# A graph network's edge pass: the eighth tile of seven groups in eight as feature columns on TensorE

## The edit

In the edge pass seven of eight groups (all but slot 7 of the ring, and not the last group) gather seven tiles. For the eighth, ScalarE (80) and VectorE (48, as 16 before and 32 after the message addition) copy columns of h into `edge_cols`, four groups ahead, and TensorE adds `edge_cols` times the source half of W1 to the expanded tile in `ps_e`. The addition and the main relu then cover seven tiles, and ScalarE takes the relu of the eighth straight from `ps_e`. Since h must stay in `acc`, the message sums move to the space of `x_sb` and `t_sb`: x is stored to HBM during the second convolution and loaded by chunks for the output; its bias is added per chunk.

```diff
+VALUES = 16
+EDGE_DVE, EDGE_FIRST = 48, VALUES
+EDGE_AHEAD = 4
+FULL_SLOT = SLOTS - 1
...
+    def has_columns(p, g, s):
+
+        return not (p == "edge" and s == FULL_SLOT) and not (isinstance(g, int) and g >= G - 1)
...
+        def copy_edge_columns(eng, copy, g, s, first, end, copied=None):
+
+            if not has_columns("edge", g, s):
+                return
+            half = index_half("edge", s)
+            eng.wait_ge(col_idx_loaded[half % 2], (half // 2 + uses(g, s, SLOTS)) * 16 + 16)
+            if not (isinstance(g, int) and g < COL_BUFS):
+                eng.wait_ge(expanded, g - COL_BUFS + 3)
+            eng.sem_inc(any_turn, 1)
+            out = edge_cols[:, s % COL_BUFS, :].bitcast(U8)
+            for e in range(first, end, VALUES):
+                row = edge_idx[0:1, half % 2, s % HALF, e:min(e + VALUES, end)]
+                for j, node in enumerate(load_addresses(eng, row, H_BASE)):
+                    last = copy(out[:, 4 * (e + j):4 * (e + j) + 4], h_bytes[:, bass.ds(node, 4)])
+            if copied is not None:
+                last.then_inc(copied, 2 if s + 1 == FULL_SLOT else 1)
...
 @block.vector
             def add_messages(g, s):
-                k, n = s % 2, tiles(g)
+                k, n = s % 2, pool_tiles("edge", g, s)
...
-            dve.wait_ge(rows_ready["edge"], CHUNKS)
-            dve.tensor_tensor(x_sb[:, :, :], x_sb[:, :, :],
-                              eb2_bc[:, :].unsqueeze(1).to_broadcast([P, NB, D]), ALU.add).then_inc(x_biased, 1)
+            for g in range(2, EDGE_AHEAD):
+                edge_columns(g, g)
...
                 add_window("edge", g, s, H)
                 if two_ahead:
                     make_onehot("edge", g + 2, s % 2)
+                later = (g + EDGE_AHEAD, (s + EDGE_AHEAD) % SLOTS)
+                has_later = not isinstance(g, int) or g + EDGE_AHEAD < G
+                if has_later:
+                    copy_edge_columns(dve, take_column, *later, 0, EDGE_FIRST)
+                if two_ahead:
                     add_messages(g + 2, (s + 2) % SLOTS)
+                if has_later:
+                    copy_edge_columns(dve, take_column, *later, EDGE_FIRST, EDGE_DVE, cols_by_dve)
...
 @block.scalar
+            act.wait_ge(h_copied, CHUNKS + 2)
+            for g in range(2):
+                edge_columns(g, g)
             act.sem_inc(acc_started["edge"], 2)
+            act.wait_ge(x_stored, 16 * CHUNKS)
             for c in range(CHUNKS):
                 act.wait_ge(self_ready, c + 1)
-                act.activation(acc[:, c * CN:(c + 1) * CN], ps_z[:, c % 2, :], ACT.Relu,
+                act.activation(messages[:, c * CN:(c + 1) * CN], ps_z[:, c % 2, :], ACT.Relu,
                                bias=eb1_col[:, 0:1]).then_inc(acc_started["edge"], 1)
+            for g in range(2, EDGE_AHEAD):
+                edge_columns(g, g)
 
             def relu_messages(g, s):
+                k, n = s % 2, pool_tiles("edge", g, s)
                 act.wait_ge(messages_added, g + 2)
-                rows = hidden[:, s % 2, 0:tiles(g), :]
+                if has_columns("edge", g, s):
+                    act.activation(hidden[:, k, COL_TILE, :], ps_e[:, k, COL_TILE * H:], ACT.Relu)
+                rows = hidden[:, k, 0:n, :]
                 act.activation(rows, rows, ACT.Relu).then_inc(hidden_ready, 1)
+                if not isinstance(g, int) or g + EDGE_AHEAD < G:
+                    edge_columns(g + EDGE_AHEAD, (s + EDGE_AHEAD) % SLOTS)
...
 @block.tensor (expand)
                 for c in range(tiles(g)):
+                    by_columns = c == COL_TILE and has_columns("edge", g, s)
                     last = pe.matmul(ps_e[:, k, c * H:(c + 1) * H], onehot_t[:, k, c * P:(c + 1) * P],
-                                     b_win[:, k, :], start=True, stop=True)
+                                     b_win[:, k, :], start=True, stop=not by_columns)
+                if has_columns("edge", g, s):
+                    pe.wait_ge(cols_by_dve, g + 2 * (G - 1) + HALF + 2)
+                    pe.wait_ge(cols_by_act, g + 2 * (G - 1) + HALF + 2)
+                    last = pe.matmul(ps_e[:, k, COL_TILE * H:], edge_cols[:, s % COL_BUFS, :], wab_sb[:, 0, :],
+                                     start=False, stop=True)
                 last.then_inc(expanded, 1)
```

More of the change, by code:

```diff
@@ L32 @@
 COL_BUFS = 4
+VALUES = 16
+EDGE_DVE, EDGE_FIRST = 48, VALUES
+EDGE_AHEAD = 4
+FULL_SLOT = SLOTS - 1
+OUT_BUFS = 3
 COL_AHEAD = 3
@@ L78, in gnn_program @@
     addr_row = nc.dram_tensor("column_addresses", (G, GE), I32, kind="Internal").ap()
+    edge_addr_row = nc.dram_tensor("edge_column_addresses", (G, P), I32, kind="Internal").ap()
+    x_tab = nc.dram_tensor("updated_rows", (NP, D), F32, kind="Internal").ap()
     extra_row = nc.dram_tensor("group_extra_windows", (G,), F32, kind="Internal").ap()
@@ L83, in tiles @@
         return LAST_TILES if isinstance(g, int) and g == G - 1 else GT
-    def has_columns(p, g):
-        return p in CONVS and not (isinstance(g, int) and g >= G - 1)
+    def has_columns(p, g, s):
+        return not (p == "edge" and s == FULL_SLOT) and not (isinstance(g, int) and g >= G - 1)
     def pool_tiles(p, g, s):
-        return COL_TILE if has_columns(p, g) else tiles(g)
+        return COL_TILE if has_columns(p, g, s) else tiles(g)
     def pool_count(p, g, s):
-        each = 16 * (COL_TILE if p in CONVS else GT)
-        return uses(g, s, SLOTS) * each + 16 * pool_tiles(p, g, s)
+        return uses(g, s, SLOTS) * (16 * (COL_TILE if has_columns(p, 0, s) else GT)) + 16 * pool_tiles(p, g, s)
     def column_use(p, g):
@@ L106, in index_half @@
     def index_half(p, s):
-        return CONVS.index(p) * HALVES + s // HALF
+        return PASSES.index(p) * HALVES - HALVES + s // HALF
     def uses(g, s, ring):
@@ L119, in sem @@
             return ctx.enter_context(nc.semaphore(name))
-        x_sb = sb("x_sb", [P, NB, D])
-        t_sb = sb("t_sb", [P, NB, D])
+        xt_sb = sb("xt_sb", [P, 2, NB, D])
+        x_sb, t_sb = xt_sb[:, 0], xt_sb[:, 1]
+        messages = xt_sb[:, :, :, :].rearrange("p k b d -> p (k b d)")
         acc = sb("acc", [P, NP])
@@ L160, in gnn_program @@
         addr_rows = acc[:, 0:RE].bitcast(I32)
+        edge_addr_rows = acc[:, RE:RE + 2 * P].bitcast(I32).rearrange("p (k e) -> p k e", k=2)
+        h_bytes = acc[0:D, :].bitcast(U8)
+        H_BASE = nc.lookup_mloc(acc).addr
         sweep_rel = hidden[:, 1, :, :].rearrange("p c f -> p (c f)")
@@ L170, in gnn_program @@
         ordered = sb("ordered", [1, 1], I32)
-        select = sb("select", [U, WU, P])
+        spare = sb("spare", [P, WU * P])
+        select = spare[0:U, :].rearrange("u (w p) -> u w p", p=P)
+        edge_cols = spare[0:D, 0:COL_BUFS * P].rearrange("d (k e) -> d k e", e=P)
+        x_rows, out_rows = (spare[:, at:at + OUT_BUFS * CB * D].rearrange("p (k b d) -> p k b d", k=OUT_BUFS, d=D)
+                            for at in (COL_BUFS * P, COL_BUFS * P + OUT_BUFS * CB * D))
         deg_stage = sb("deg_stage", [U, 2, HG * WU])
@@ L174, in gnn_program @@
         rel_rows_b = sb("rel_rows_b", [P, RE], BF16)
+        edge_idx = rel_rows_b[0:1, :].bitcast(I32).rearrange("a (h s e) -> a h s e", h=2, s=HALF)
         gmin, gmax, base_f = (sb(n, [P, 2]) for n in ("gmin", "gmax", "base_f"))
@@ L332, in within, with load_addresses @@
                                       "the table holds windows up to the group's greatest target")
-        def load_addresses(eng, row):
+        def load_addresses(eng, row, base=U_BASE):
             _, values = nc.values_load_multi_w_load_instructions(
-                row, engines=[eng.engine], min_val=U_BASE, max_val=U_BASE + 4 * (N - 1),
+                row, engines=[eng.engine], min_val=base, max_val=base + 4 * (N - 1),
                 skip_runtime_bounds_check_because="sources are nodes, at most N - 1")
-            return [nc.s_assert_within(v - U_BASE, 0, 4 * (N - 1), skip_runtime_bounds_check_because=
+            return [nc.s_assert_within(v - base, 0, 4 * (N - 1), skip_runtime_bounds_check_because=
                                        "sources are nodes, at most N - 1") for v in values]
@@ L451, in fetch_rows @@
                 return body
-            sp.wait_ge(rel_stored, 48)
+            sp.wait_ge(rel_stored, 64)
             sp.wait_ge(table_stored["conv1"], 16 * STORES["conv1"])
@@ L471, in store_sources, with store_x, store_x_list, store_early @@
                     store_source(c, c % 2, a_stored[when][c % 2])
-            for_groups(sp, fetch_rows("conv2"), {HALF - 1: lambda c, g: store_source(c, 0, a_stored_early)}, BEHIND + 1)
-            late_lists(sp, store_sources)
+            def store_x(c):
+                sp.wait_ge(x_updated, c + 1)
+                sp.dma_start(x_tab[bass.ds(c * CN, CN), :].rearrange("(b p) d -> p b d", p=P),
+                             x_sb[:, bass.ds(c * CB, CB), :]).then_inc(x_stored, 16)
+            def store_x_list(chunks, when):
```

(133 more changed lines are left out.)

8 lines of the change are left out of this document (4 added, 4 removed).

## What the kernel has to compute

```python
h = relu(layernorm(x))
ef = concat([h[src], h[dst]])              # src, dst with self loops
m = relu(ef @ W1 + b1)                     # 128 hidden features
agg = segment_sum(m @ W2 + b2, dst, n)
x = x + agg / max(counts, 1)[:, None]
```

## The kernel as it stood

| | before |
|---|---|
| time, median of 3 | 5649.64 us (5644.03 to 5651.69) |
| profiled execution: time, span | 5644.12 us, 5642.3 us |
| busy: POOL, ACT, DVE, PE | 4123.0, 3299.6, 3090.6, 2942.4 us |
| chain that ended last | POOL 58%, issue 21%, ACT 12%, DVE 3%, PE 2% |
| edge pass gathers (L537, from the source table) | 1563, mean 967 ns |
| granted TensorE clock, mean | 0.667 of full speed |

### Profiler output for the unedited kernel

The page is one execution under the profiler, slowest core; times in us unless marked ns, Lnnn a source line. Parts: engine busy times, 40 slices in busy tenths (PEclk is TensorE's granted clock), DMA queues, the critical chain, the costliest instruction groups (busy, mean ns, idle before and its releaser), DMA issues.

```text
span 5642.3 us, 109792 instructions
## 1 busy us (share of the span) xinstructions
PE 2942.4 (52%) x15876; PEld 2663.3 (47%) x15877; DVE 3090.6 (55%) x25008; ACT 3299.6 (58%) x29212; POOL 4123.0 (73%) x4416
## 2 busy tenths in 40 slices
PE   4454444444444455555545555676555555555555
PEld 3344444444444344444444444565555555555555
DVE  5576666666666477776666667443333333333333
ACT  4898888888888699999988889421111111111111
POOL 2677777777777677777777777577777777777776
PEclk9656565555556665555555555577777777777787
DMA  2211111111111111111111111233333333333332
GB/s 51 45 29 30 30 30 30 31 30 30 30 30 30 27 28 31 32 32 32 32 34 32 32 32 31 68 105 85 84 85 86 85 86 86 86 86 86 86 86 75
DMA packets 275429, 292.60 MB, mean 52 GB/s; under 512 B 129044, under 2 KB 180386, under 8 KB 274358
## 3 DMA queue, kind: packets, MB, share of 16 engines
q0 software_dynamic: 137568, 192.36, 14.0%
q1 hardware_dynamic: 136012, 94.14, 5.9%
q10 hardware_dynamic: 1168, 0.30, 0.0%
HBM read 261.61 MB, written 24.87 MB: 51 GB/s over the span
## 4 chain that ended last, share of the span: by engine, by line
POOL 58%; issue 21%; ACT 12%; DVE 3%; PE 2%; ACTq 1%; DVEq 1%; DMA 1%; POOLq 1%; SPq 0%
POOL gath L537 58%; ACT hidden L1043 10%; ACTq L336 1%; PE ps_a L1237 1%; DVE hidden L796 1%; PE ps_z L1220 0%; DVEq L336 0%; DVEq L373 0%; PE ps_a L1172 0%; ACT b_win L1049 0%; DVE hi_hot L665 0%; DVE onehot L616 0%; PE ps_z L1210 0%; POOLq L543 0%; ACT acc L1037 0%
## 5 line engine op out<-in xcount | busy, mean ns | idle before, releaser
L537 POOL DMA_INDIRECT gath<-conv_table,idx x2736 | 2582.1, 944 | 883.0 <-issue 830.2
L1043 ACT ACTIVATE hidden<-acc 64x4 uint8 x28080 | 2762.9, 186 | 244.7 <-issue 235.0
L1237 PE MATMUL ps_a<-onehot,gath 128*64 128x128 f32 x5472 | 1243.2, 419 | 1498.8 <-DMA gath<-conv_table,idx 1076.6
L796 DVE TENSOR_REDUCE hidden<-acc 64x4 uint8 x21840 | 1589.4, 165 | 793.9 <-issue 791.8
L537 POOL DMA_INDIRECT gath<-source_table,idx x1563 | 1510.9, 967 | 509.2 <-issue 475.7
L1237 PEld LDWEIGHTS ps_a<-onehot,gath 128*64 128x64 f32 x5472 | 1098.4, 224 | 1563.9 <-issue 930.2
L1136 ACT ACTIVATE hidden<-hidden 128x1024 f32<-128x1024 f32 x196 | 206.6, 1054 | 1690.3 <-DVE hidden L913 1690.3
L1348 PE MATMUL ps_e<-b_win,onehot_t 128*128 128x128 f32 x3126 | 657.8, 396 | 813.5 <-DVE onehot_t L901 813.5
L1348 PEld LDWEIGHTS ps_e<-b_win,onehot_t 128*128 128x128 f32 x3126 | 611.3, 300 | 849.9 <-issue 470.1
L913 DVE TENSOR_TENSOR hidden<-ps_e,gath 128x1024 f32<-128x1024 f32 x196 | 239.4, 1221 | 1258.5 <-DMA gath<-source_table,idx 1243.2
L744 DVE TENSOR_TENSOR onehot<-ps_a,rel_col 128x1024 f32<-128x1024 f32 x588 | 715.2, 1216 | 123.3 <-issue 114.8
(11 more groups left out here) (131 smaller groups left out, 1163.3 us busy)
## 6 DMA issues: line engine op xcount, KB each, us to landing
rel_bc<-relative_targets_bf SPq DMA_DIRECT2D x196, 256.0 KB
gath<-conv_table,idx POOLq DMA_INDIRECT x2736, 2.4
gath<-source_table,idx POOLq DMA_INDIRECT x1563, 2.5
b_win<-target_table SPq DMA_DIRECT2D x196, 64.0 KB
source_table<-onehot_t SPq DMA_DIRECT2D x25, 256.0 KB, 2.5
target_table<-hidden SPq DMA_DIRECT2D x25, 256.0 KB, 2.5
conv_table<-t_sb SPq DMA_DIRECT2D x5, 640.0 KB, 7.7
conv_table<-t_sb SPq DMA_DIRECT2D x25, 128.0 KB, 2.0
```

The lines of the kernel that those rows point to most:

```text
L537: pool.indirect_dma_start(out=gath[:, s, c, 0:width], out_offset=None, in_=table, in_offset=bass.IndirectOffsetOnAxis(ap=idx[:, s, c:c + 1 ...
L796: columns = column_steps(dve, lambda out, col: dve.tensor_reduce(out.unsqueeze(2), col.unsqueeze(2), AX_X, ALU.max), p, 0, BY_DVE, cols_by ...
L1043: columns = column_steps(act, lambda out, col: act.activation(out, col, ACT.Copy), p, BY_DVE, BY_COLS, cols_by_act)
L1237: last = pe.matmul(ps_a[0:lhs.shape[1], k, 0:W], lhs, onehot[:, k, c, :], start=(c == 0), stop=(c == n - 1))
```

## Measured

Change in run time: -3.3%.

The changed kernel took 5459.95 us (median of 4, 5458.19 to 5466.27) against 5647.41 us before in the same runs: 187.5 us less, a ratio of 0.967 with a 95% interval of 0.9653 to 0.9686. The profiled execution is the slowest of the four: 5466.27 us, span 5464.5 us, 177.8 us under the span before.

What follows compares the result with a forecast made beforehand. The prediction took GpSimd's back-to-back gathers to bound the edge pass: 171 fewer save 217 us, less some 40 us for lag and waits, so 5650 - 175 = 5475 us, range 5425 to 5550.

Steps and rivals of the forecast that it cites:

- 171 gathers fewer on an engine that stays the limit: Edge pass: GpSimd, issuing gathers back to back, drops 171 gathers at 1.27 us each, 217 us off the path.
- The prediction's 217 us: Edge pass: 171 gathers saved at 1.27 us of GpSimd's time each, if GpSimd stays the limit.
- The consumers' room: Edge pass: with the columns, eight groups take ScalarE 69 us and VectorE near 66 us, against GpSimd's 72.4 us.
- The consumers then lag and win little back: At the edge pass's start, 16 us of columns delay the first relu, GpSimd fills eight slots and waits; little is regained.
- Some 40 us for this lag and the waits: Taken off the 217 us gain for the edge pass's starting lag and waits among GpSimd, ScalarE and VectorE: some 40 us.
- The way to a slower kernel: Edge-pass relu, sum, expansion and addition chain with columns, over 11.5 us a group: about 5710 us; slower given 0.03.

## Afterwards

### Why the prediction was right

Predicted were 5475 us, range 5425 to 5550, faster; measured 5459.95 us.

**Main cause: 171 gathers fewer on an engine that stays the limit.** This step was right. GpSimd, which issues the gathers one after the other, set the time before and after, so the time fell by what 171 gathers cost it. With the change whole but the 171 gathers put back, the kernel took 5668.05 us, 201.8 us more by the profiled spans, and more than the 5647.41 us before the change. So the columns, the product on TensorE and the store of x bring nothing by themselves; they make the gathers dispensable. By rows the 177.8 us between the two profiled spans are:

| | us |
|---|---|
| 171 gathers at 0.945 us and a pause of 0.305 us | -213.8 |
| gathers lengthened by VectorE: 33.9 before, 53.8 after | +19.9 |
| one wait of GpSimd for a free slot, 18.43 us less its usual pause | +18.1 |
| the stretch from the last gather to the end: 18.9 before, 16.8 after | -2.1 |
| sum (measured -177.8) | -177.9 |

The prediction's 217 us went by 1.27 us a gather, a mean with the old lengthening in it; the undisturbed price is 1.25 us.

**The consumers' room: right.** From rows of the convolution, 98 ns a column on ScalarE and 92 ns on VectorE, I put their need at 69 and 66 us for eight groups, under GpSimd's 72.4. (VectorE's own terms, 8.6 us in seven groups and 3.6 in the eighth, add up to 64 and not 66; nothing hung on it.) While they were behind and free to run, eight groups took them 65.7 to 69.7 us. The margin is real but thin: with one VectorE instruction a group longer by 0.46 us and undisturbed gathers, they became the limit, and the kernel took 5497.76 us.

**"The consumers then lag and win little back": wrong in its second half.** They lagged by 71 us at group 8, since ScalarE's columns of groups 2 and 3 stand before its first relu, and were 2.3 us behind at group 88. 18 us of that went because GpSimd stood still; the rest they won back, 3 to 8 us in each eight groups until they had caught up. What stays as a loss is only GpSimd's standstill, 18.43 us at 3725 us, while all its slots were full. With those columns copied earlier, in ScalarE's idle time, the standstill was 0.88 us and the kernel took 5447.07 us.

**"Some 40 us for this lag and the waits": the size held by luck.** By the profiled spans 39 us of the 217 were lost, by the medians 30. The makeup was another one. 3 us are the price of a gather (1.25 against 1.27 us). 18.1 us were the standstill; waits among the engines cost GpSimd nothing more. 19.9 us are gathers that got longer, a term that the prediction did not name. Their cause is VectorE's transposed one-hot, 747 ns once a group: with it left out of all groups but two, a gather took 945 ns on the average in place of 984, and the kernel 5411.18 us, 48.8 us less. A gather that is held because it begins under that instruction ends 0.80 to 0.84 us after it, and most that began before it and are caught end 0.11 to 0.14 us after it.

The instruction was there before too, as often, and cost 28.1 us: 33.9 less 5.8 of another meeting (the bias addition over all of x, 6.82 us, which held one gather for 6.77 us and is gone). Now it costs 53.8, and the traces show where. It does not meet gathers more often at the costly moments: in both kernels 61 of these instructions began either 0.45 to 0.66 us after a gather's start or within 0.08 us of a start, and the other 134 and 133 cost gathers about 29 and 31 us. But those 61 cost about 2 us before and about 24 us now. What differs is VectorE's work just before: then the copy of a slot's index (165 of 195), now mostly column copies (146 of 194). First the kernel before, then the changed one, both 0.53 us after a gather's start:

```profile
4549.85 0.94 POOL L537 DMA_INDIRECT gath<-source_table,idx  x1 [0.30 <-issue]
4550.31 0.16 DVE L760 COPY idx<-src_col 128x8 int32 x1
4550.38 0.92 DVE L901 TENSOR_SCALAR onehot_t<-rel_bc,pidx 128x1024 f32<-128x1024 bf16 x1
...
4363.10 1.10 DVE L866 TENSOR_REDUCE spare<-acc 64x4 uint8 x16 [0.52 <-issue]
4363.59 1.39 POOL L609 DMA_INDIRECT gath<-source_table,idx  x1 [0.30 <-issue]
4364.12 0.73 DVE L978 TENSOR_SCALAR onehot_t<-rel_bc,pidx 128x1024 f32<-128x1024 bf16 x1
```

In the first the one-hot got longer (0.92 us), in the second the gather (1.39 us). In the changed kernel itself, 0.45 to 0.66 us after a gather's start, 37 one-hots right behind column copies cost gathers 0.42 us each on the average, and 7 that began after VectorE had stood idle cost them 0.08 us and took 0.90 us themselves. So the copies lengthen no gather alone, but the one-hot costs more behind them. This is read from the traces; no run changed the order, and why it matters stays open.

**The way to a slower kernel**, a group with columns taking over 11.5 us in a chain of relu, sum, expansion and addition, did not come: the chain ran two groups apart beside the columns, and from group 8 on no eight groups in a row took over 76.3 us.

**A caution on the chain of waits.** GpSimd's part of it fell from 58% to 47%, which reads as if it limited less. But outside the one standstill GpSimd never paused for more than 0.32 us in the pass. Where slots came free just in time the chain passes over to the consumers, without their costing time.

### What to carry to other kernels

When work moves from a limiting engine to idle ones, sum each consumer's load over the whole ring period. Here a group with columns takes ScalarE some 9 us (7.93 + 0.26 + 0.94 in its timeline) while its seven gathers take 8.8 (7 x 1.25): that is harmless because the eighth group has no columns and eight slots smooth it out. A lag of the consumers costs what it makes the limiting engine stand, and what is left of it at the end, so put the early work into time that was idle anyway. And list the VectorE instructions that read two SBUF inputs, or are a tensor_scalar from SBUF to SBUF, beside an engine that issues indirect DMAs: here 0.75 us a group cost 48.8 us of 5460.

### What I had not expected of the hardware

- An indirect DMA's issue on GpSimd, 0.94 us alone, that begins under a VectorE tensor_scalar (747 ns, SBUF to SBUF) still takes 0.82 us from that one's end: 1.40 us in one row.
- tensor_tensor with both inputs in SBUF (1.21 us) held it longer, 1.76 us in the row shown; the same instruction with a broadcast PSUM column did not hold it at all (0.94 us), nor did 8208 column copies by tensor_reduce (mean 945 ns without the one-hot).
- What VectorE did just before can decide which of the two waits: at the same moment of a gather the one-hot took 0.92 us and the gather 0.94 behind an index copy, 0.73 and 1.39 behind column copies.
- Beside gathers of twice the width, ScalarE's column copies cost what they cost in the convolutions: 160 in 6.38 + 9.61 us, 100 ns each, against 98 ns.
